# Shifted copies moved to ScalarE, whole sums on VectorE, norms by tile, new orders and a reworked conditioning stage

### What does this kernel compute?

```python
x = x + tanh(g_xattn) * (gelu(h) * h) @ ctx      # h = layernorm(x) @ ctx.T, per sequence
def shift_tokens(t):            # second half of the features comes from the token before
    a, s = jnp.split(t, 2, -1)
    s = jnp.pad(s, ((0, 0), (1, 0), (0, 0)))[:, :-1]
    return jnp.concatenate([a, s], -1)
def attn_layer(x, Wqkv, qs, ksc, Wo):   # 16 heads of 64
    q, k, v = split(x @ Wqkv, 3)
    q = l2norm(q) * qs; k = l2norm(k) * ksc
    q, k = rotary(q), rotary(k)          # with a position-dependent scale
    out = local_attention(q, k, v)       # windows of 32, each sees itself and the one before
    return out @ Wo
def ffn_layer(x, ...):
    hg = layernorm(x) @ W1 + b1
    a, gate = split(hg, 2)
    return a * gelu(gate) @ W2 + b2
y = layernorm(x)
for i in range(6):
    y = attn_layer(shift_tokens(y), ...) + y
    y = ffn_layer(shift_tokens(y), ...) + y
out = x + tanh(g_ffn) * y
```

### What does the change do?

YF loses its shift; ScalarE copies each unit's YF into one buffer YT (two instructions, the second shifted), which the projections read, and the sum YC into XS in the same way. The two VectorE sums become one 128x256 instruction each. The clamp, logarithm and exponential of the query and key norms run for each tile of 128 tokens instead of for both. All four lists, and the chunks' order, are new. In the conditioning stage the identity is the second load of its queue, the two gates are loaded from ScalarE's queue, VectorE starts products earlier, five products of zeros run on TensorE ahead of the identity's wait, the bf16 mask copy is gone, and the layers' rotation tables are made inside the loop.

```diff
-CHUNKS = [..., (1, 0), (0, 4), (0, 5), (1, 4), (1, 5), (1, 1), (1, 2), (1, 3)]
+CHUNKS = [..., (1, 0), (0, 4), (0, 5), (1, 1), (1, 4), (1, 5), (1, 2), (1, 3)]
+WARM = 5
 # sync: loads
-            for i in range(4):
+            sp.dma_start(X1[:, quarter(0), :], x_v[:, quarter(0), :]).then_inc(x_in[0], 16)
+            sp.dma_start(ident[:, :], c_ident).then_inc(ident_in, 16)
+            for i in range(1, 4):
                 sp.dma_start(X1[:, quarter(i), :], x_v[:, quarter(i), :]).then_inc(x_in[i], 16)
-            sp.dma_start(ident[:, :], c_ident).then_inc(ident_in, 16)
-            sp.dma_start(gates[:, 0:1], ...)      # now ScalarE's queue, behind the first CTX quarter
-            sp.dma_start(gates[:, 1:2], ...)
 # tensor
+            pe.wait_ge(warm_in, 1)
+            for _ in range(WARM):
+                mm(KB[0][:, :], T1[:, 0, 0:P], T1[:, 0, :], start=True, stop=True)
             pe.wait_ge(ident_in, 16)
...
-            pe.wait_ge(const_in, 16 * 3)
-            pe.wait_ge(f_x1, NB)
-            pe.wait_ge(bf_done, 2)
             def step(n):
-                turn(n - 2, 7)
-                qkv(n - 1, 7)
-                sims(n - 2, 1, 1)
-                sims(n - 2, 1, 2)
-                sims(n - 2, 1, 3)
-                qkv(n - 1, 8)
-                qkv(n - 1, 9)
-                ffn_in_mm(n - 4, 0)
-                qkv(n - 1, 10)
-                ffn_in_mm(n - 4, 1)
-                attend(n - 3, 1, 0)
                 qkv(n - 1, 11)
-                attend(n - 3, 1, 1)
+                turn(n - 1, 1)
                 ffn_in_mm(n - 4, 2)
                 project(n - 3, 0)
+                turn(n - 1, 2)
+                turn(n - 1, 3)
                 qkv(n, 0)
+                sims(n - 1, 0, 0)
                 project(n - 3, 1)
-                turn(n - 1, 0)
                 qkv(n, 1)
-                turn(n - 1, 1)
-                turn(n - 1, 2)
-                qkv(n, 2)
-                turn_xs(n - 3)
-                sims(n - 1, 0, 0)
-                turn(n - 1, 3)
-                qkv(n, 3)
-                turn(n - 1, 4)
                 sims(n - 1, 0, 1)
                 sims(n - 1, 0, 2)
                 sims(n - 1, 0, 3)
+                qkv(n, 2)
+                turn(n - 1, 4)
                 turn(n - 1, 5)
+                qkv(n, 3)
                 turn(n - 1, 6)
+                turn_xs(n - 3)
+                ffn_out_mm(n - 4)
                 qkv(n, 4)
-                ffn_out_mm(n - 4)
-                turn_xn(n - 3)
                 attend(n - 2, 0, 0)
                 sims(n - 1, 1, 0)
                 attend(n - 2, 0, 1)
+                sims(n - 1, 1, 1)
                 qkv(n, 5)
                 qkv(n, 6)
+                turn(n - 1, 7)
+                turn_xn(n - 3)
+                qkv(n, 7)
+                sims(n - 1, 1, 2)
+                attend(n - 2, 1, 0)
+                sims(n - 1, 1, 3)
+                attend(n - 2, 1, 1)
+                qkv(n, 8)
+                qkv(n, 9)
+                ffn_in_mm(n - 3, 0)
+                qkv(n, 10)
+                ffn_in_mm(n - 3, 1)
+                turn(n, 0)
 # tensor, qkv(n, i)
-                    if n < NB: pe.wait_ge(yf_in, n + 1)
-                    else: pe.wait_ge(y_ready, n + 1)
+                    pe.wait_ge(yt_ready, n + 1)
+                if n == 0 and i < 2:
+                    pe.wait_ge(f_x1, NB - 1 + i)
-                mm(KB[i % 2][:, :], YF[:, n % NB, t * P:(t + 1) * P], Wqkv[...], ...)
+                mm(KB[i % 2][:, :], YT[:, t * P:(t + 1) * P], Wqkv[...], ...)
 # scalar: step(n) is a new order with evac_y(n), skew(n - 3), roots(n - 1, 1) and roots(n, 0)
+            def evac_y(n):
+                act.wait_ge(yf_in, n + 1) if n < NB else act.wait_ge(y_ready, n + 1)
+                after(act, chunk_mm, 12 * n)
+                f(YT[0:D // 2, :], YF[0:D // 2, n % NB, :], ACT.Copy)
+                f(YT[D // 2:D, 1:SEQ], YF[D // 2:D, n % NB, 0:SEQ - 1], ACT.Copy).then_inc(yt_ready, 1)
+            def skew(q):
+                act.wait_ge(yc_ready, q + 1)
+                after(act, xs_mm, q)
+                f(XS[0:D // 2, :], YC[0:D // 2, q % 2, :], ACT.Copy)
+                f(XS[D // 2:D, 1:SEQ], YC[D // 2:D, q % 2, 0:SEQ - 1], ACT.Copy).then_inc(xs_ready, 1)
-            def roots(m):            # Ln, Exp over RC[:, :, :, :]
+            def roots(m, t):         # over RC[:, t, :, :]; the table load with t == 1 alone
 # vector: step(n) is a new order
-                tt(XS[LO, m % 2, 0:SEQ], M0[LO, 0:SEQ], YF[LO, m % NB, 0:SEQ], ALU.add)
-                tt(XS[HI, m % 2, 1:SEQ + 1], M0[HI, 0:SEQ], YF[HI, m % NB, 1:SEQ + 1], ALU.add).then_inc(yc_ready, 1)
+                tt(YC[:, m % 2, :], M0[:, 0:SEQ], YF[:, m % NB, :], ALU.add).then_inc(yc_ready, 1)
-                tt(YF[LO, q % NB, 0:SEQ], M0[LO, 0:SEQ], XS[LO, q % 2, 0:SEQ], ALU.add)
-                tt(YF[HI, q % NB, c:c + SEQ], M0[HI, 0:SEQ], XS[HI, q % 2, 1:SEQ + 1], ALU.add).then_inc(y_ready, 1)
+                tt(YF[:, q % NB, :], M0[:, 0:SEQ], YC[:, q % 2, :], ALU.add).then_inc(y_ready, 1)
 # gpsimd: step(n) is a new order with clamp(n - 1, 0), clamp(n - 1, 1); norm now of unit n - 2
```

More of the change, by code:

```diff
@@ L82, in flamingo_kernel @@
         X1 = sb("X1", [P, NB * TILES, D])
-        YF = sb("YF", [P, NB, SEQ + 1])
+        YF = sb("YF", [P, NB, SEQ])
+        YT = sb("YT", [P, SEQ])
         SQ = sb("SQ", [P, SQS, CH])
@@ L100, in flamingo_kernel @@
         OTS = sb("OTS", [P, BLK, SEQ])
-        XS = sb("XS", [P, 2, SEQ + 1])
+        YC = sb("YC", [P, 2, SEQ])
+        XS = sb("XS", [P, SEQ])
         XN = sb("XN", [P, TILES, D])
@@ L143, in flamingo_kernel @@
         tab_done = sem("tab_done")
+        warm_in = sem("warm_in")
         f_stats = sem("f_stats")
@@ L156, in flamingo_kernel @@
         f_x1 = sem("f_x1")
-        bf_done = sem("bf_done")
         xt_mm = sem("xt_mm")
         yf_in = sem("yf_in")
+        yt_ready = sem("yt_ready")
         chunk_mm = sem("chunk_mm")
@@ L187, in flamingo_kernel @@
         yc_ready = sem("yc_ready")
+        xs_ready = sem("xs_ready")
         xs_mm = sem("xs_mm")
@@ L483, in sims @@
                     if m == 0 and t == 0:
+                        pe.wait_ge(const_in, 16 * 3)
                         for a in range(2):
-                            mm(SP[:, a, :, :], identb[:, :], wide(maskb[:, t:t + 1, :], 1, BLK), start=True,
+                            mm(SP[:, a, :, :], ident[:, :], wide(mask[:, t:t + 1, :], 1, BLK), start=True,
                                stop=False, skip_group_check=True)
@@ L551, in turn_xs @@
                     return
-                pe.wait_ge(yc_ready, q + 1)
+                pe.wait_ge(xs_ready, q + 1)
                 pe.wait_ge(yf_in, NB)
@@ L556, in turn_xs @@
                 for t in range(TILES):
-                    last = tr(M1[:, t * P:(t + 1) * P], XS[:, q % 2, t * P:(t + 1) * P], ident[:, :])
+                    last = tr(M1[:, t * P:(t + 1) * P], XS[:, t * P:(t + 1) * P], ident[:, :])
                 last.then_inc(xs_mm, 1)
@@ L619, in _ @@
             f = act.activation
-            for i in range(4):
+            act.dma_start(CTX[:, quarter(0), :], ctx_v[:, quarter(0), :]).then_inc(ctx_in[0], 16)
+            act.dma_start(gates[:, 0:1], wide(g_xattn.rearrange("(a n) -> a n", a=1), 0, P)).then_inc(gates_in, 16)
+            act.dma_start(gates[:, 1:2], wide(g_ffn.rearrange("(a n) -> a n", a=1), 0, P)).then_inc(gates_in, 16)
+            for i in range(1, 4):
                 act.dma_start(CTX[:, quarter(i), :], ctx_v[:, quarter(i), :]).then_inc(ctx_in[i], 16)
@@ L653, in _ @@
             act.wait_ge(const_in, 16 * 3)
-            f(maskb[:, :, :], mask[:, :, :], ACT.Copy).then_inc(bf_done, 1)
-            f(identb[:, :], ident[:, :], ACT.Copy).then_inc(bf_done, 1)
+            act.preload_act_table_set("natural_log_exp_and_others")
             def step(n):
-                square(n - 1, 5)
-                exps(n - 2, 1)
                 gelu(n - 4, 0)
+                gelu(n - 4, 1)
                 square(n - 1, 6)
-                gelu(n - 4, 1)
+                evac_turned(n - 1, 0)
                 square(n - 1, 7)
-                evac_o(n - 3, 1)
+                evac_turned(n - 1, 1)
+                evac_y(n)
+                premask(n - 1, 0)
+                evac_turned(n - 1, 2)
+                square(n, 0)
                 gelu(n - 4, 2)
[L666 to L669, removed]
+                roots(n - 1, 1)
+                evac_turned(n - 1, 3)
                 square(n, 1)
-                evac_turned(n - 1, 1)
-                evac_turned(n - 1, 2)
                 square(n, 2)
-                evac_turned(n - 1, 3)
                 evac_turned(n - 1, 4)
-                normalize_xs(n - 3)
+                skew(n - 3)
                 evac_turned(n - 1, 5)
@@ L679, in step @@
                 evac_turned(n - 1, 6)
+                premask(n - 1, 1)
                 square(n, 4)
-                premask(n - 1, 1)
```

(124 more changed lines are left out.)

26 lines of the change are left out of this document (7 added, 19 removed).

### Where does the old version spend its time?

How to read it: one execution, slowest core, us unless ns; L and a number is a source line. 1 busy time by engine, 2 the same in 40 slices (tenths; PEclk the granted TensorE clock), 3 DMA queues, 4 the chain that set the end, 5 groups by cost and what they waited for, 6 DMA issues and landing times.

```text
span 1490.8 us, 54535 instructions
## 1 busy us (share of the span) xinstructions
PE 1436.3 (96%) x23106; PEld 973.6 (65%) x23106; DVE 1358.4 (91%) x2280; ACT 1099.9 (74%) x1762; POOL 1154.6 (77%) x1158
## 2 busy tenths in 40 slices
PE   6779999999999999999999999999999999999986
PEld 5346666666666666666666666666666666666665
DVE  7689999999999999999999999999999999999963
ACT  4467777777777777777777777777777877777762
POOL 3867887788788778878878887887888788778850
PEclk9889999999999999999999999999999999999998
DMA  7011211121122112112211311211131121112112
GB/s 219 1 28 29 47 38 29 28 55 43 43 62 65 29 29 66 47 43 60 52 29 28 84 43 43 62 37 29 42 84 43 43 50 34 29 29 55 29 32 52
DMA packets 50602, 70.39 MB, mean 47 GB/s; under 512 B 9396, under 2 KB 24248, under 8 KB 50360
## 3 DMA queue, kind: packets, MB, share of 16 engines
q1 hardware_dynamic: 47816, 64.28, 18.7%
q10 hardware_dynamic: 2544, 2.62, 0.6%
HBM read 18.64 MB, written 1.05 MB: 13 GB/s over the span
## 4 chain that ended last, share of the span: by engine, by line
PE 91%; DVE 3%; POOL 2%; ACT 2%; issue 1%; DMA 1%; SPq 0%; POOLq 0%; DVEq 0%; ACTq 0%
PE KB L443 34%; PE TQ L474 12%; PE M L544 10%; PE TQ L528 10%; PE SP L496 10%; PE M L581 9%; PE M L594 4%; POOL T L1100 1%; PE M L565 1%; PE M L557 1%; DMA gates<-in_g_ffn 1%; ACT SQ L771 0%; PE SP L350 0%; DVE T L910 0%; DVE T L913 0%
## 5 line engine op out<-in xcount | busy, mean ns | idle before, releaser
L443 PE MATMUL KB<-Wqkv,YF 128*128 128x512 f32 x1152 | 594.0, 612 | 13.6 <-DVE T L913 12.1
L1089 POOL TENSOR_TENSOR T<-T 128x512 f32<-128x512 f32 x384 | 482.8, 1274 | 143.2 <-DVE T L913 143.0
L1100 POOL TENSOR_TENSOR T<-T,RN 128x512 f32<-128x512 f32 x384 | 390.6, 1044 | 18.4 <-ACT RN L702 18.3
L910 DVE TENSOR_TENSOR T<-KB,TA 128x512 f32<-128x512 f32 x384 | 261.1, 680 | 17.8 <-ACT SQ L771 13.6
L771 ACT ACTIVATE SQ<-KB 128x512 f32<-128x512 f32 x384 | 228.8, 596 | 52.2 <-PE KB L443 43.8
L913 DVE TENSOR_TENSOR T<-KB,TB 128x512 f32<-128x512 f32 x384 | 261.0, 680 | 0.0
L1075 POOL TENSOR_TENSOR PB<-PB,RS 128x1024 f32<-128x1024 f32 x96 | 182.7, 1903 | 88.4 <-DVE RS L966 88.4
L443 PEld LDWEIGHTS KB<-Wqkv,YF 128*128 128x128 f32 x1152 | 189.2, 191 | 91.2 <-issue 55.5
L924 DVE TENSOR_REDUCE SSQ<-SQ 128x8 f32<-128x512 f32 x384 | 244.1, 667 | 0.7 <-ACT SQ L771 0.7
L474 PEld LDWEIGHTS TQ<-ident,T 128*128 128x128 f32 x1536 | 179.4, 142 | 99.9 <-issue 76.3
L474 PE MATMUL TQ<-ident,T 128*128 128x128 f32 x1536 | 224.7, 279 | 5.3 <-POOL T L1100 3.8
(11 more groups left out here) (76 smaller groups left out, 1656.1 us busy)
## 6 DMA issues: line engine op xcount, KB each, us to landing
PW<-PT SPq DMA_DIRECT2D x336, 128.0 KB
Wqkv<-in_L_ffn_Wqkv SPq DMA_DIRECT2D x15, 512.0 KB, 4.4
Wo<-in_L_ffn_Wo SPq DMA_DIRECT2D x6, 512.0 KB, 5.1
PW<-PT SPq DMA_DIRECT2D x48, 64.0 KB
W<-in_L_ffn_W SPq DMA_DIRECT2D x6, 341.0 KB
Wqkv<-in_L_ffn_Wqkv ACTq DMA_DIRECT2D x3, 512.0 KB, 9.5
T<-in_ctx ACTq DMA_DIRECT2D x4, 256.0 KB, 6.9
X<-in_x SPq DMA_DIRECT2D x4, 256.0 KB, 6.2
```

The source lines that it names most:

```text
L443: mm(KB[i % 2][:, :], YF[:, n % NB, t * P:(t + 1) * P], Wqkv[:, layer(n) % 2, c * CH:(c + 1) * CH], start=True, stop=True).then_inc(chunk_ ...
L910: tt(T1[:, (8 * n + i) % T1S, :].rearrange("p (k d) -> p k d", k=HPC), raw.rearrange("p (k d) -> p k d", k=HPC), wide(TA[:, layer(n):layer ...
L1089: tt(v, v, T2[:, (8 * n + i) % T2S, :], ALU.add).then_inc(added, 1)
L1100: tt(v, v, wide(r.rearrange("p (h a) -> p h a", a=1), 2, DH), ALU.mult).then_inc(qk_ready, 1)
```

### How long did it take before?

| | before |
|---|---|
| median of 3 runs | 1487.21 us |
| profiled execution: its own time, its span | 1492.59 us, 1490.8 us |
| TensorE busy (PE) | 1436.3 us, 96% |
| VectorE busy (DVE) | 1358.4 us, 91% |
| GpSimd busy (POOL) | 1154.6 us, 77% |
| ScalarE busy (ACT) | 1099.9 us, 74% |
| chain that ended last, by engine | PE 91%, DVE 3%, POOL 2%, ACT 2%, issue 1%, DMA 1% |
| one half sum, DVE L887 and L888, 64x256 | 0.40 us and 0.43 us |

### Faster or slower?

Run time went down by 1.3%.

The changed kernel takes 1471.74 us (median of 4 runs, 1467.08 to 1473.31); the kernel before takes 1489.3 us on the same chip (4 runs, 1487.13 to 1491.44). The ratio is 0.9868, with a 95% interval of 0.9848 to 0.9887: 17.6 us less by the medians. The profiled execution of the changed kernel took 1467.08 us (span 1465.3 us) and is the fastest of its four, while the profiled one of before lies above its median, so the two traces differ by 25.5 us, 8 us more than the medians.

What follows compares the result with a forecast made beforehand. The prediction took TensorE to bound the loop and summed 9 us (loop), 5 us (start) and 1 us (end) to 15 us less, forecasting 1472 us, between 1455 and 1489 us.

Steps and rivals of the forecast that it cites:

- The loop: TensorE's list: two entries fewer into small tiles save 0.2 to 0.4 us a unit, 9 to 18 us; taken as 9.
- a dearer entry: TensorE going into attention on 64x64 tiles: a projection holds it 1.06 us in one place, 0.96 us in another.
- The half sums are worth nothing by themselves: VectorE loses half sums, about 0.4 us twice a unit; claimed worth nothing by themselves, as TensorE bounds the loop.
- The start: Ahead of the loop: gates behind one quarter of the context and identity second in its queue bring 5 us.
- The end: Shorter last steps, with attention done within the unit's step, may give 1 to 2 us; 1 in the sum.
- The way to the other side: Projections wait for single YT: a 0.7 us stall in each of 48 units costs 34 us, giving about 1506 us.
- ScalarE's copies: Four new copies a unit, about 0.4 us each, lift ScalarE from 22.5 to about 24.1 of 28.9 us; still fits.

### Why was the prediction right, and which steps were not?

The time came out where it was predicted (1472 us; 1471.74 us measured), but not by its sum: that it came so close is luck. The main cause has two parts of equal size, 9 us each between the two traces: TensorE's common unit became 0.23 us shorter, because it goes into small tiles less often and VectorE's sums no longer come in halves, and the pipeline fills 9.3 us sooner, for the greater part because the norms are made tile by tile. The prediction had the first half of the first part and nothing of the second.

**The loop: TensorE's list visits small tiles four times in a unit instead of six.** This step was right, in mechanism and size. It was priced at 0.10 to 0.20 us for each entry and taken as 9 us; the trace has 9.1 us over 45 units, and the common unit fell from 28.88 to 28.65 us. TensorE has no wait in the common unit of either kernel, and every group that doesn't touch small tiles takes the same time in both (0.86 us a projection), so the 0.23 us can be counted: what the groups beside small tiles take above that comes to about 1.06 us in the six visits and 0.78 us in the four, and 0.05 us go back, as three similarity groups that stood in a row now stand apart. With two visits added again, and all else of the changed kernel kept, TensorE took 0.20 us more for each of them; the unit grew by 0.70 us, as two waits for VectorE came with them, and the kernel by 27 us. The price is paid half on the way in and half on the way out, which the prediction had not seen: 0.95 us instead of 0.86 us for a projection ahead of small tiles, and 0.10 us more for the one behind them. The 1.06 us that it read as a dearer entry is a projection between two attention groups, which pays both. The Trainium skill, "TensorEngine Tiling (Array Packing)", section "Key Properties", says that a change of the tiling mode drains TensorE. The trace agrees for 128x128 against the smaller sizes, with these 0.10 us; between 64x64 and 64x32 tiles it shows next to no cost, as a group of 32 similarities takes 0.38 us between attention groups and 0.37 us where three of them stand in a row (1.10 us together), and there the measurement decides.

**"The half sums are worth nothing by themselves" held for the old list alone.** The prediction read off the full TensorE that VectorE's relief could not matter. With the sums split into halves again in the new lists the unit took 29.15 us and the kernel 1489.34 us, as long as the kernel before (ratio 0.9995, 0.9979 to 1.0011). VectorE's sums stand ahead of the rotations that free a projection's bank, and the new list asks for that bank 0.7 us after it is free; with halves it is freed 1.0 us later. In the old list whole sums left the unit at 28.87 us. That kernel, which leaves out the later layers' shift, took 8.8 us less than the kernel before, but of the 9.7 us between the two traces only 2.8 us are seen in the units, and 5.4 us stand ahead of the first altered sum. So the shorter list and the whole sums give 28.65 us only together. A full TensorE said what the old list could gain from VectorE, and nothing on what the new list would need of it.

**The pipeline's fill was left out.** From the first projection to the first output projection the changed kernel takes 68.28 us instead of 77.57 us, 9.3 us less. GpSimd could scale the first tile's rows once four sums were there. GpSimd of the changed kernel, where L1107 is the clamp and L1125 the scaling:

```profile
48.75 0.29 POOL L1107 TENSOR_SCALAR RC<-SSQ 128x32 f32<-128x32 f32 x1 [1.62 <-DVE SSQ L950]
...
50.74 4.05 POOL L1125 TENSOR_TENSOR T<-T,RN 128x512 f32<-128x512 f32 x4 [0.47 <-ACT RN L716]
```

and of the kernel before, where L1082 is the clamp:

```profile
59.88 0.38 POOL L1082 TENSOR_SCALAR RC<-SSQ 128x64 f32<-128x64 f32 x1 [1.28 <-DVE SSQ L924]
```

TensorE's first turned group (the first four transposes of scaled rows) started at 53.34 us instead of 63.40 us. Here is the stretch from the first projection to this group: its window and length, the busy time of PE, PEld, DVE, ACT and POOL, the granted clock, and the DMA's share and GB/s. The first line is the kernel before, the second the changed kernel, the third the changed kernel with the norms of its first three units made for both tiles together again:

```profile
41.04:63.40 22.36, 15.20 (x31) 4.83 (x31) 16.29 (x27) 9.56 (x16) 18.66 (x31) 0.90 0.00 1
36.76:53.34 16.58, 13.85 (x22) 4.27 (x23) 11.10 (x18) 6.33 (x12) 9.20 (x9) 0.79 0.00 0
38.55:60.39 21.84, 14.13 (x29) 4.61 (x29) 14.77 (x24) 7.63 (x14) 7.65 (x8) 0.91 0.00 0
```

So 5.8 of the 9.3 us lie in this stretch, and the norms by tile make nearly all of them: without them, and with the group again behind the unit's last projection, 5.3 us come back, and TensorE waits 4.51 us for GpSimd's scaled rows at its end. The clock doesn't, as it was lower in the changed kernel, 0.79 against 0.90. Over the whole fill, that third kernel took 88.03 us, with 18.3 us of such waits: the new lists depend on the norms by tile and fill more slowly than the old ones without them. The other 3.5 us lie behind the first turned group, 51.70 us instead of 55.21 us. The granted clock was higher there (0.97 against 0.86), and the old lists with whole sums took 52.29 us at 0.89; how much of this is the clock and how much the new order stays open. The tables, which GpSimd made ahead of the loop from 41.28 to 49.55 us, look guilty in the trace of before and are not: made ahead of the loop again in the changed kernel, they left the fill at 68.27 us, and in the kernel before GpSimd had caught up by 57.34 us, where it waited 1.61 us for VectorE.

**The start was mis-sized.** The prediction gave it 5 us for the earlier identity and gates. The two traces show 4.3 us, but four other kernels with the new start began to project at 38.5 to 38.7 us and two with the old one at 39.1 and 39.5 us. Among those the start brings 0.4 to 1.0 us, so most of the 4.3 us is spread between traces. TensorE's first transposes do come early, at 8.96 us instead of 11.69 us, but at 22.11 us TensorE waits 2.23 us for VectorE's normalized rows: the head start ran into VectorE. The products of zeros and the loads' order were not tried alone.

**The end was given 1 to 2 us and brought nothing that repeats.** The two traces show 2.8 us less behind the 45 units (63.93 us against 66.73 us), but four other kernels with the new lists took 66.9 to 68.3 us there, and two others with the old lists 65.0 and 65.3 us.

**The way to the other side did not come up.** The single buffer YT was feared to cost 0.7 us in each unit. TensorE waited for it once, at the start, for 2.6 us. ScalarE's copies take 0.41 to 0.42 us, as estimated, and ScalarE has room: 331.98 of 400 us.

So the sum of 15 us (9 for the loop, 5 for the start, 1 for the end) came near the 17.6 us of the medians because the missing fill and the overrated start and end leaned opposite ways. What repeats over the traces adds up as well: 7 to 9 us for the loop, 8 to 9 us for the fill and up to 1 us for the start.

### What carries over to other kernels?

When one engine is full, count what its own order costs: here each change from 128x128 products to small tiles and back was up to 0.2 us, and standing small groups together, with the whole sums, saved 0.23 us of the common unit. Then look at every bank or buffer that the denser order will ask for sooner, and at the slowest path that frees it, even on an engine that TensorE doesn't wait for in the old order: with VectorE's sums in halves the new list was slower than the old one (29.15 us a unit against 28.88 us). In a pipeline of 48 units the fill counts as much as 0.2 us in each unit; look there for a first stage that waits for a whole when a half would let it begin.

### What did the runs show of the hardware?

- A VectorE sum over 128 partitions took 0.42 us on average, as long as one over 64 partitions (0.40 and 0.43 us).
- With 128 similarities in a row on 64x32 tiles TensorE waited 8 times inside them, 10.3 us together and up to 1.7 us, for nothing that the profile names; with 32 and 96 in a row the kernel before had 2 such waits, 0.8 us together. The seven that last over 1 us begin within 0.4 us of the landing of a 16 KB packet of the instruction queue.
- In the kernel before, TensorE idle until 11.69 us, the first transposes started 0.21 us apart, and 0.11 us apart from 22.58 us on. In the changed kernel products of zeros ran from 1.58 us on: they started 0.85 us apart at first and 0.43 us apart from 7.48 us on, and the transposes behind them were 0.11 us apart from 9.10 us. A factor of two is that of TensorE's two clock levels (1.2 and 2.4 GHz): where the granted clock reads 0.57, from 62 to 70 us of the kernel before, a projection took 1.91 us instead of 1.02 us. But the granted clock of the first 20 us reads 1.00 in both traces, so for the start the lower level is inferred from the distances and not shown by the clock's record.
